# First cross attention on pairs of heads: projected queries and keys in two halves of the array, and maxima turned on VectorE

### What is the reference?

```python
x = x + _L0_xattn_ref(_layernorm(x), ctx_768, Wq, Wk, Wv, Wo, bo)   # changed here
x = x + _L0_ffn_ref(_layernorm(x), ...)
x = x + _L1_xattn_ref(_layernorm(x), ctx_768, ...)
x = x + _L1_ffn_ref(_layernorm(x), ...)

def _L0_xattn_ref(x, context, Wq, Wk, Wv, Wo, bo):
    q = (x @ Wq).reshape(b, n, 16, 64).transpose(0, 2, 1, 3)
    k = (context @ Wk).reshape(b, -1, 16, 64).transpose(0, 2, 1, 3)
    v = (context @ Wv).reshape(b, -1, 16, 64).transpose(0, 2, 1, 3)
    sim = jnp.einsum('bhid,bhjd->bhij', q, k) * 64 ** -0.5
    attn = jax.nn.softmax(sim, axis=-1)
    out = jnp.einsum('bhij,bhjd->bhid', attn, v)
    return out.transpose(0, 2, 1, 3).reshape(b, n, 16 * 64) @ Wo + bo
```

### What was edited?

T and M go. Queries and keys are projected for two heads at once (2 x 64 = 128 partitions, queries in columns 0 to 255 of one bank, keys in 256 to 511), and their high and low parts stored. The scores and the maxima contract over 64 partitions, for one head rows 0 to 63 of the array, for the other rows 64 to 127, in turns and into two different banks. The shift by the maximum is now a fourth product of the scores, ones times a row of negated maxima. There are 64 units, pairs of heads; the exponentials, the low part and the reduction of the maxima each take 1024 columns over two banks. Of PSUM, the scores have two tiles of two banks, the maxima one tile of two banks, the projections one bank and the outputs one bank. VectorE turns the maxima in blocks of 32 x 32, and four DMAs carry them for every two pairs. The leads are 5 units for the projections and 4 for the maxima, and the values follow one unit behind; the ring of exponentials holds two pairs in place of four heads. The first block transposes Wq and Wk in place of multiplying them. In the diff, most removed lines of the second block are left out; they stand in the listing above.

```diff
 
-        banks = [ctx.enter_context(nc.psum_tensor(f"bank{i}", [P, 512], F32)) for i in range(8)]
+        wide = [ctx.enter_context(nc.psum_tensor(f"wide{i}", [P, 1024], F32)) for i in range(4)]
+        banks = [wide[i // 2][:, 512 * (i % 2):512 * (i % 2) + 512] for i in range(8)]
...
-        m_hi = sb("m_hi", [P, H0, C], F16)
-        m_lo = sb("m_lo", [P, H0, C], F16)
+        wq_hi = sb("wq_hi", [P, H0 * DH0], F16)
+        wq_lo = sb("wq_lo", [P, H0 * DH0], F16)
+        wk_hi = sb("wk_hi", [P, H0 * DH0], F16)
+        wk_lo = sb("wk_lo", [P, H0 * DH0], F16)
...
             @block.sync
             def _(sp):
                 sp.dma_start(ctx_raw[0:C, :], ctx_t).then_inc(ld_ctx, 16)
-                sp.dma_start(wq_t[0:DH0, :, :], l0_wq_t).then_inc(ld_wq, 16)
-                sp.dma_start(wk_t[0:DH0, :, 0:C], l0_wk_t).then_inc(ld_wk, 16)
+                for par in range(2):
+                    rows = slice(DH0 * par, DH0 * par + DH0)
+                    sp.dma_start(wq_t[rows, :, :], l0_wq_t[:, par:H0:2, :]).then_inc(ld_wq, 16)
+                    sp.dma_start(wk_t[rows, :, :], l0_wk_t[:, par:H0:2, :]).then_inc(ld_wk, 16)
                 sp.dma_start(wv_raw[0:C, :], l0_wv).then_inc(ld_wv, 16)
                 sp.dma_start(xres[:, :, :], x).then_inc(ld_x, 16)
                 sp.dma_start(wo[:, :, :], l0_wo).then_inc(ld_wo, 16)
...
                 nc.scalar.activation(wv_hi[0:C, :], wv_raw[0:C, :], ACT.Copy).then_inc(wv_hi_ready, 1)
                 for n in range(NM):
                     act.wait_ge(p0_mm, n + 1)
-                    nc.scalar.activation(m_hi[:, 4 * n:4 * n + 4, :],
-                                         banks[n % 8][:, :].rearrange("p (h c) -> p h c", h=4)[:, :, 0:C],
+                    rows, high, _ = weights[n // 2]
+                    nc.scalar.activation(high[0:rows, 512 * (n % 2):512 * (n % 2) + 512], banks[n][0:rows, :],
...
 
             @block.tensor
             def _(pe):
...
+                pe.wait_ge(fills, 2)
+                for n in range(NM):
+                    if n == 0:
+                        pe.wait_ge(ld_wq, 32)
+                    if n == 2:
+                        pe.wait_ge(ld_wk, 32)
+                    for j in range(4):
+                        of = (wq_t, wk_t)[n // 2][:, 4 * (n % 2) + j, :]
+                        last = nc.tensor.transpose(banks[n][0:weights[n // 2][0], P * j:P * j + P], of, ident[:, :])
+                    last.then_inc(p0_mm, 1)
...
         def sb1(name, shape, dt=F32):
             return scratch.enter_context(nc.sbuf_tensor(name, shape, dt))
 
...
+        RING = 2
+        NP = B * HP
+        qk_hi = sb1("qk_hi", [P, HP, 2 * S], F16)
+        qk_lo = sb1("qk_lo", [P, HP, 2 * S], F16)
+        p32 = sb1("p32", [P, 2, 2 * QT * S])
+        p_hi = sb1("p_hi", [P, RING, 2 * QT * S], F16)
+        p_lo = sb1("p_lo", [P, RING, 2 * QT * S], F16)
+        neg_max = sb1("neg_max", [P, 2, 32], F16)
+        neg_max_t = sb1("neg_max_t", [P, 2, 32], F16)
+        shift_rows = sb1("shift_rows", [P, HP, S], F16)
+        all_ones = sb1("all_ones", [P, P], F16)
+        rsum = sb1("rsum", [P, QT, 2])
+        score_bank, max_bank, qk_bank, o_bank = wide[0:2], wide[2], banks[6], banks[7]
+        LEAD_QK, LEAD_MAX, LAG_PV = 5, 4, 1
+        PEEL = 3
         SCALE0 = DH0 ** -0.5
 
...
+        qk_done, qk_hi_ready, qk_lo_ready, max_done, max_read, shift_turned = (
+            sem(n) for n in ("qk_done", "qk_hi_ready", "qk_lo_ready", "max_done", "max_read", "shift_turned"))
+        rows_clear, scores_done, p32_ready, lo_ready, pv_done, sum_inverted, o_read = (
+            sem(n) for n in ("rows_clear", "scores_done", "p32_ready", "lo_ready", "pv_done", "sum_inverted", "o_read"))
+        max_clear = sem("max_clear")
         shift_row = [sem("shift_row_even"), sem("shift_row_odd")]
 
         def steps(eng, step):
 
...
+            for s in range(-LEAD_QK, PEEL):
                 step(0, s)
             with eng.Fori(0, B - 1) as b:
...
+                for s in range(PEEL, PEEL + HP):
                     step(b, s)
...
+            for s in range(PEEL, HP + LAG_PV):
                 step(B - 1, s)
 
         def there(b, s):
 
...
+            return not isinstance(b, int) or 0 <= HP * b + s < NP
 
         def count(b, s):
...
+            return b * HP + s
+
+        def half(par):
+            return slice(DH0 * par, DH0 * par + DH0)
 
         with nc.Block() as block:
             @block.tensor
             def _(pe):
...
+                def project(b, s):
+
+                    wait(pe, qk_lo_ready, count(b, s))
+                    tokens = bass.ds((b + s // HP) * S, S)
+                    w = slice(P * (s % HP), P * (s % HP) + P)
+                    for rows, at, wh, wl, th, tl in ((P, 0, wq_hi, wq_lo, zt_hi, zt_lo), (C, S, wk_hi, wk_lo, ctx_hi, ctx_lo)):
+                        dst = qk_bank[:, at:at + S]
+                        nc.tensor.matmul(dst, wh[0:rows, w], th[0:rows, tokens], start=True, stop=False)
+                        nc.tensor.matmul(dst, wh[0:rows, w], tl[0:rows, tokens], start=False, stop=False)
+                        last = nc.tensor.matmul(dst, wl[0:rows, w], th[0:rows, tokens], start=False, stop=True)
+                    last.then_inc(qk_done, 1)
+
+                def maxima(b, s):
+                    pe.wait_ge(qk_hi_ready, count(b, s) + 1)
+                    wait(pe, max_read, count(b, s))
+                    slot = s % HP
+                    for q in range(QT):
+                        for par in range(2):
+                            at = QT * S * par + S * q
+                            last = nc.tensor.matmul(max_bank[:, at:at + S], qk_hi[half(par), slot, P * q:P * q + P],
+                                                    qk_hi[half(par), slot, S:2 * S], start=True, stop=True)
+                    last.then_inc(max_done, 1)
+
+                def scores(b, s):
                     if s % 2 == 0:
...
+                        pe.wait_ge(shift_row[(s // 2) % 2], b * 128 + 64 * (s // 4 + 1))
+                    if isinstance(b, int) and count(b, s) == 0:
+                        pe.wait_ge(rows_clear, 2)
                     wait(pe, p32_ready, count(b, s) - 1)
...
+                    pe.wait_ge(qk_lo_ready, count(b, s) + 1)
+                    slot = s % HP
                     for k in range(QT):
...
+                        keys = slice(S + P * k, S + P * k + P)
+
+                        def product(par, n):
+                            rows = half(par)
+                            left = (qk_hi[rows, slot, keys], qk_lo[rows, slot, keys], qk_hi[rows, slot, keys],
+                                    all_ones[rows, :])[n]
+                            right = (qk_hi[rows, slot, 0:S], qk_hi[rows, slot, 0:S], qk_lo[rows, slot, 0:S],
+                                     shift_rows[rows, slot, :])[n]
+                            at = QT * S * par + S * k
+                            return nc.tensor.matmul(score_bank[s % 2][:, at:at + S], left, right, start=(n == 0),
+                                                    stop=(n == 3))
+                        for n in range(4):
+                            product(0, n)
+                            last = product(1, n)
                     last.then_inc(scores_done, 1)
 
                 def values(b, s):
...
+                    ring = s % RING
                     pe.wait_ge(lo_ready, count(b, s) + 1)
...
+                    wait(pe, o_read, count(b, s))
+                    for par in range(2):
+                        h = 2 * (s % HP) + par
+                        for q in range(QT):
+                            c0 = (DH0 + 1) * (2 * q + par)
+                            dst = o_bank[:, c0:c0 + DH0 + 1]
+                            for k in range(QT):
+                                tile = b * QT + (s // HP * QT + k)
+                                at = QT * S * par + S * k + P * q
+                                nc.tensor.matmul(dst, p_hi[:, ring, at:at + P], v_hi[:, tile, h, :], start=(k == 0),
+                                                 stop=False)
+                                nc.tensor.matmul(dst[:, 0:DH0], p_hi[:, ring, at:at + P], v_lo[:, tile, h, :],
+                                                 start=False, stop=False)
+                                last = nc.tensor.matmul(dst, p_lo[:, ring, at:at + P], v_hi[:, tile, h, :], start=False,
+                                                        stop=(k == QT - 1))
                     last.then_inc(pv_done, 1)
 
                 def step(b, s):
                     if not isinstance(b, int):
...
                         u = s - LAG_PV
...
+                        tiles = [b * QT + (u // HP * QT + k) for k in range(QT)]
+                        work_out(pe, [count(b, s) - 1, count(b, s) + 1, count(b, s + LEAD_MAX) + 1, count(b, s + LEAD_MAX)],
```

(102 more changed lines are left out.)

93 lines of the change are left out of this document (1 added, 92 removed).

### Where does the old version spend its time?

How to read it: one execution, slowest core, us unless ns; L and a number is a source line. 1 busy time by engine, 2 the same in 40 slices (tenths; PEclk the granted TensorE clock), 3 DMA queues, 4 the chain that set the end, 5 groups by cost and what they waited for, 6 DMA issues and landing times. The chain is left out here.

```text
span 668.2 us, 18687 instructions
## 1 busy us (share of the span) xinstructions
PE 584.4 (87%) x5500; PEld 421.8 (63%) x5500; DVE 495.5 (74%) x1261; ACT 427.5 (64%) x897; POOL 321.6 (48%) x417
## 2 busy tenths in 40 slices
PE   1988999999999997989878999999699999996454
PEld 1557989989889895978744566665345555553112
DVE  3987777777777773478878777777688787784797
ACT  2865877878778786445445766666266676675244
POOL 3713767667677678444216767777341111112102
PEclk9989999999999999899969999999679999998555
DMA  9000000000000000600000000000000000000001
GB/s 215 9 1 2 3 2 0 0 0 0 0 0 0 0 0 9 223 1 1 1 7 18 18 16 16 18 20 18 1 1 2 0 0 1 0 2 1 0 1 63
DMA packets 11257, 11.26 MB, mean 17 GB/s; under 512 B 4299, under 2 KB 9942, under 8 KB 10806
## 3 DMA queue, kind: packets, MB, share of 16 engines
q1 hardware_dynamic: 11222, 10.83, 5.9%
HBM read 7.55 MB, written 1.05 MB: 13 GB/s over the span
## 5 line engine op out<-in xcount | busy, mean ns | idle before, releaser
L430 POOL TENSOR_TENSOR p_lo<-p,p_hi 128x512 f16<-128x512 f32 x128 | 147.7, 1155 | 79.6 <-ACT p L406 79.5
L404 ACT ACTIVATE p_hi<-bank 128x512 f16<-128x512 f32 x128 | 76.4, 597 | 39.7 <-PE bank L358 36.2
L1366 DVE TENSOR_REDUCE neg_max<-bank 128x2 f32<-128x512 f32 x128 | 85.0, 688 | 22.5 <-PE bank L1259 18.7
L1346 ACT ACTIVATE arena_v<-bank 128x512 f32<-128x512 f32 x128 | 75.1, 590 | 35.3 <-PE bank L1276 34.6
L449 DVE TENSOR_REDUCE neg_max<-bank 128x2 f32<-128x512 f32 x128 | 86.5, 679 | 0.5
L1192 POOL TENSOR_TENSOR mix<-mix,arena_v 128x256 f32<-128x256 f32 x96 | 70.0, 729 | 23.9 <-DVE arena_v L1145 18.9
L406 ACT ACTIVATE p<-bank 128x512 f32<-128x512 f32 x128 | 75.8, 592 | 0.0
L440 DVE TENSOR_TENSOR t_lo<-bank,t_hi 96x512 f16<-96x512 f32 x64 | 43.9, 685 | 39.8 <-ACT t_hi L412 39.7
L1073 ACT ACTIVATE arena_v<-bank 128x256 f32<-128x256 f32 x128 | 49.1, 383 | 37.5 <-DVE arena_v L1145 28.9
L356 PE MATMUL bank<-t_hi,ctx_halves 97*128 97x256 f16 x256 | 70.2, 274 | 2.0 <-ACT p L406 2.0
L357 PE MATMUL bank<-t_lo,ctx_halves 96*128 96x256 f16 x256 | 69.8, 273 | 0.0
(11 more groups left out here) (267 smaller groups left out, 1526.6 us busy)
## 6 DMA issues: line engine op xcount, KB each, us to landing
arena_v<-in_f_w SPq DMA_DIRECT2D x1, 2048.0 KB, 7.8
arena_o<-k_mix SPq DMA_DIRECT2D x64, 32.0 KB, 1.9
xres<-in_x SPq DMA_DIRECT2D x1, 1024.0 KB, 13.0
out<-xres SPq DMA_DIRECT2D x4, 256.0 KB, 2.1
arena_o<-in_ctx_t SPq DMA_DIRECT2D x1, 768.0 KB, 7.6
arena_v<-in_ctx_tok SPq DMA_DIRECT2D x1, 768.0 KB, 4.6
arena_o<-in_l_wq_t SPq DMA_DIRECT2D x1, 512.0 KB, 9.4
wo<-in_l_wo SPq DMA_DIRECT2D x1, 512.0 KB, 12.8
```

Of the source, the lines that this page charges most:

```text
L404: nc.scalar.activation(p_hi[:, s % RING, :], score_bank[r][:, :], ACT.Exp, scale=SCALE0)
L430: nc.gpsimd.tensor_tensor(p_lo[:, r, :], p32[:, s % 2, :], p_hi[:, r, :], ALU.subtract).then_inc(lo_ready, 1)
L1346: nc.scalar.activation(p1[:, s % RING1, :], score_bank[s % 2][:, :], ACT.Exp, scale=SCALE1).then_inc(p1_ready, 1)
L1366: nc.vector.tensor_reduce(neg_max1[:, g, QT * j:QT * j + QT], max_bank[s % 2][:, :].rearrange("p (q k) -> p q k", q=QT), AX.X, ALU.max, ne ...
```

### What were the times without the change?

| | before |
|---|---|
| time, median of 3 runs | 666.54 us (666.23 to 667.46) |
| the profiled execution's own time; span of its records | 669.93 us; 668.2 us |
| mean granted TensorE clock, share of full speed | 0.927 |
| first block | 0 to about 45 us |
| first attention: first score product, last value product | 56.9 us, 263.9 us |
| 120 to 180 us: busy TensorE, VectorE, ScalarE, GpSimd | 59.45, 46.00, 48.57, 42.47 us |
| granted clock there | 1.00 |
| 45 to 50 us, the filling of the pipeline: granted clock | 0.50 |
| reduction of a head's maxima, 128 x 512 (VectorE) | mean 0.679 us |
| reciprocal of the sums, 128 x 4 (VectorE) | mean 0.165 us |

### What was predicted before the run?

TensorE bound before; then loops through single buffers, 3.1 to 3.15 us a pair against 3.16 plus gaps. 64 pairs save 1 to 6 us, fill and drain add one, the start saves half to one: 4 off, 662.5 us, range 652 to 676.

### Faster or slower?

The kernel now needs 0.63% more time.

The kernel took 670.63 us (median of 4, 670.14 to 671.44) against 666.38 us before (median of 4): a ratio of 1.0063, 95% interval 1.0045 to 1.008. The profiled execution took 670.25 us, its span is 668.5 us. The profiled execution of before was 3.4 us above its median, so spans of those two don't show the difference; a second trace of the kernel before (span 664.6 us) is used beside it.

A forecast was written before the change was run, and what follows sets the result against it.

The forecast's parts named there:

- the two halves of the array run at once: First attention, TensorE: sixteen score and four maxima products cost as eight and two, 0.88 and 0.22 us a pair.
- The way to the other side that was named as strongest: First attention: array halves not at once, TensorE 3.6 us a pair, 28 us more, 694 us; slower in all 0.28.
- TensorE would no longer bound: First attention: TensorE needs 2.50 us a pair, 0.66 less than for two heads before; loops through single buffers bound instead.
- a pair would take 3.1 to 3.15 us: First attention: the pace set by two loops through single buffers, against 3.16 us plus small loop gaps before.
- The body was to save about 4 us: First attention, 64 pairs at 3.1 to 3.15 us against 3.16 plus loop gaps: 1 to 6 us saved.
- The loop named first: First attention, over two pairs: GpSimd's low part, values, next scores, both exponentials; 6.2 us, 3.1 a pair.
- The loop named second: First attention, over one pair: single projection and output banks chain projection, values, reciprocal, output, low half; 3.1 us.
- the term for fill and drain: Both ends of the first attention's pipeline: longer links cost one more microsecond.
- lose its zero fills: Start of the kernel: no zero fills any more, half to one microsecond less.

### Why was the prediction wrong in its direction, and right about the pace inside a pass?

The main cause of the outcome: the change took work from TensorE, but a loop of dependences through GpSimd then set the pace at almost the old value, and the drain of the pipeline, bound by the same loop, lost more than the body gained. A pass of eight pairs took 25.8 us where sixteen heads had taken 26.2, and the seven passes of the loop 2.5 us less. With each pair set beside the second of its two heads, the fill cost 0.1 us, the last ten heads 3.0 and the way from the last exponential to the last value product 2.7: 3.3 us more for the first attention. The time rose by 4.2 us.

- That the two halves of the array run at once was right. Sixteen products of 64 rows took 0.87 us where 0.88 was forecast. The way to the other side that was named as strongest, that they would not, did not come about.
- That TensorE would no longer bound, and that a pair would take 3.1 to 3.15 us, was right inside a pass, 3.11 on average. The forecast set this against 3.16 us plus loop gaps of the kernel before and gave the changed kernel none; with its turn of about 4.0 us a pair takes 3.23, against 3.28 for two heads before. The body was to save about 4 us. It saved 2.5, or about 3.2 if the speeding up of the old kernel in its last pass is counted with the drain.
- The loop named first (GpSimd's low part, values, the scores after the next, both exponentials) was forecast at 6.2 us for two pairs and measured at 6.23. Two of its terms were off and cancel, which is luck: GpSimd takes 2.13 us where 2.3 was forecast, and 0.2 us pass between the last value product and the scores, for which there was no term. It is the loop that binds: with the values moved one unit later, so that scores no longer stand behind values that wait for GpSimd, the kernel took 657.4 us, 13.2 less; with the same buffers but the values in their old place 669.9 us; with GpSimd's step cut from 2.13 to 1.16 us, by half its columns, 659.8 us.
- The loop named second (projection, values, reciprocal, output, low half) was forecast at 3.1 and is 3.00 us. It was not what bound: with the low half done before the output, which cuts it, the time was 672.0 us. It is not shown to be next either: both ways of relieving GpSimd's loop ended at 3.00 us a pair, but with the values moved and this loop cut too the pairs came 2.99 us apart, at 658.0 us.
- The step that failed is the term for fill and drain, "one more microsecond". It measured 5.8 us, 5.7 of them in the drain when a pair is set beside the second of its two heads (6.0 and 4.4 when beside the first). Two things were left out, both in the drain. The kernel before is bound by TensorE, so when the T and maxima products have run out, its last ten heads come 1.24 us apart for 1.6: its drain speeds up. The changed kernel is bound by a loop in which the projections and maxima have no part, and its last pairs stay 3.08 us apart. That it is this loop was tested: with the values moved one unit later the last five pairs took 11.1 us, with the buffers alone 15.4 as in the changed kernel. And a pair is twice a head: from its last exponential to the last value product it takes 5.4 us for 2.7.
- The start was to lose its zero fills, half to one microsecond. That gain does not show: the first projection came 1.3 us later than in one trace of the kernel before and 0.6 earlier than in the other.

About 0.5 us of the last 2.7 is clock. TensorE had been idle for 2.27 us when the last pair's values came, and they start 0.05 us apart where the others start 0.03 apart; the granted clock (third number from the right in the second row below) was 0.59 on average from 264 to 267 us, near its level of 1.2 GHz. In the kernel before the last values came 0.03 us apart. In two variants of the changed kernel whose last five pairs also take 15.4 to 15.6 us (low half before the output; larger buffers alone), the last 24 products took 0.70 and 0.76 us, not 1.25, and the way from the last exponential to the last value product 4.9 and 5.0, not 5.4.

```profile
265.05 0.24 PE L385 MATMUL wide<-arena_v,p_hi 128*128 128x65 f16 x1 [2.27 <-POOL p_lo L439]
265.10 0.24 PE L387 MATMUL wide<-arena_v,p_hi 128*128 128x64 f16 x1
```

```profile
264.00:267.00 3.00, 1.50 (x24) 1.34 (x24) 0.38 (x2) 0.00 (x0) 0.99 (x1) 0.59 0.00 0
```

At the other end, the way from the first projection to the first score product took 0.9 us longer (12.3 for 11.4). These are projections of the second and third pair of the changed kernel:

```profile
46.86 0.40 PE L332 MATMUL wide<-zt_halves,wq_hi 128*128 128x256 f16 x1 [0.20 <-DVE qk_lo L465]
...
49.74 0.39 PE L332 MATMUL wide<-zt_halves,wq_hi 128*128 128x256 f16 x1
```

One unit takes 2.88 us there (46.86 to 49.74), projection, high half, low half in turn, and TensorE, idle between, was granted half its clock (0.50 from 50 to 55 us, its level of 1.2 GHz): the products start 0.21 us apart, not 0.11. The row of that stretch (the clock third from the right):

```profile
50.00:55.00 5.00, 3.50 (x20) 1.53 (x18) 3.26 (x5) 1.19 (x2) 0.00 (x0) 0.50 0.00 0
```

From 43 to 57 us the changed kernel was granted 0.61 on average, the kernel before 0.88 in one execution and 0.76 in the other. How much of the 0.9 us this is was not tested; the same way took 12.3 to 13.0 us in the runs with the change.

Left open: why a pass loses about 1 us at the turn of the loop (0.7 in the kernel before), and the 0.9 of the 4.2 us that lie outside the first attention, which is less than the start of the attention varies between executions.

### What carries over to other kernels?

When a change takes the bounding engine's work away, add up the loops of dependences at the new sizes, over one unit and over two, before counting the gain. Here that gave the pace to 1%: an engine busy 2.1 of 3.1 us, and idle in every row, was the link that mattered, and one more unit of distance between scores and values was worth 13 us. Then price both ends separately from the body. With units of twice the size, the way from the last exponential to the end took twice as long (5.4 for 2.7 us). And ask whether the work that ends first is a link of what binds. In the kernel bound by TensorE it was, and the drain sped up (1.24 for 1.6 us a head). In the loop through GpSimd it was not, and the drain kept its pace (3.08 us a pair). With that loop cut, the pace of 3.00 us a pair fell to 2.05 once the projections had ended. The Trainium skill, TensorEngine Tiling (Array Packing), PSUM Bottleneck, warns that tiling speeds up TensorE but not the reading of PSUM; in this case the engines that read PSUM had room too (VectorE busy 46.6 and ScalarE 45.4 of 60 us), and the limit was the order in which the engines wait for one another.

### What did the runs show of the hardware?

- Operations of twice the length cost a little less than two: an exponential of 1024 columns over two banks 1024 ns against 2 x 597, GpSimd's subtraction 2127 against 2 x 1155, the reduction of the maxima 1223 against 2 x 679. Pairing saves 183 ns of 2310 on GpSimd and 170 of 1194 on ScalarE.
- VectorE turns a 128 x 32 tile of float16 in 32 x 32 blocks in 0.21 us, where the kernel before used a TensorE product and a VectorE copy, each of 0.27 us, for every four heads. The four DMAs that carry the rows on take 2.1 us to issue.
- Value products of 65 columns, each with its own load of 128 x 128 weights, start 0.03 us apart in all traces at the full granted clock, and 0.05 apart in the last pair of the changed kernel, at 0.59.
